# Logit layout with the head innermost, the mask penalty on ScalarE, and a straight-line GpSimd program

### What does this kernel compute?

```python
def _gat_conv(x, src, dst, W, al, ar, b, act):
    z = (x @ W).reshape(N, H, F)
    el = jnp.sum(z * al, axis=-1)
    er = jnp.sum(z * ar, axis=-1)
    e = jax.nn.leaky_relu(el[src] + er[dst], 0.2)
    m = jax.ops.segment_max(e, dst, num_segments=N)
    ex = jnp.exp(e - m[dst])
    s = jax.ops.segment_sum(ex, dst, num_segments=N)
    alpha = ex / s[dst]
    msg = z[src] * alpha[..., None]
    out = jax.ops.segment_sum(msg, dst, num_segments=N) + b
    return act(out)
```

### Which lines change?

The logits get the order (window, chunk, node, head), so one VectorE instruction of 600 elements adds both terms where three of 200 stood. The penalty of edges outside a node is computed by ScalarE from the one-hot `coh`, under two new semaphores (`keys_made`, `pen_made`; `ga_keys`, `ga_pen` in the path for overfull windows). The drain after a window's one-hots is dropped, and `dve_step` is raised in fewer and larger steps. One of four small copies in `tops` goes, since two tiles now share storage. ScalarE's evacuation of the sums reads with a stride. GpSimd's program has all 98 blocks written out instead of loops of three; each gather reads its indices straight from `row_idx` instead of a small tile that GpSimd copied four columns at a time.

```diff
-            e = er.rearrange("p (w j h) -> p w h j", j=WN, h=H)
-            for c in range(CH):
-                v.tensor_tensor(lg[:, 0:nw, c], bc(rows[:, :, c, F + 1:XC], 3, WN), e, ALU.add)
-            paced(d, step)
-            v.tensor_scalar(pen[:, 0:n, :], coh[:, par, 0:n, :], 1.0, BIG, ALU.subtract, ALU.mult)
+            e = er.rearrange("p (w j h) -> p w j h", j=WN, h=H)
+            v.tensor_tensor(lg[:, 0:nw], bc(rows[:, :, :, F + 1:XC], 3, WN), bc(e, 2, CH), ALU.add)
+            d.drain()
...
+            if pens is not None:
+                d.wait_ge(s("pen_made"), pens)
+            else:
+                d.wait_ge(s("ga_pen"), extra_pens)
...
-            for q in range(P // BQ):
+            for q in range(1, P // BQ):
                 v.tensor_copy(top_r[:, q, :], top_p[q * BQ:(q + 1) * BQ, :])
...
-                    one_hots(d, n % OHS, rec_sl[:, g, w, :], ckey[:, g, w * CH + c:w * CH + c + 1], c)
-                d.drain().then_inc(s("onehot_made"), 1)
+                    last = one_hots(d, n % OHS, rec_sl[:, g, w, :], ckey[:, g, w * CH + c:w * CH + c + 1], c)
+                last.then_inc(s("onehot_made"), 1)
...
                     for n in todo:
                         adjacency(b, n)
-                        d.sem_inc(s("dve_step"), 1)
+                    d.sem_inc(s("dve_step"), len(todo))
...
-                    paced(d, 1)
+                    d.drain().then_inc(s("dve_step"), 3)
...
+        def penalties(oh, out):
+
+            return act_(flat(out), flat(oh), ACT.Copy, scale=BIG, bias=-BIG)
...
                     todo = list(steps_of(layer, g))
+                    act.wait_ge(s("keys_made"), b * NG + (ng + keys_through(layer, g)))
+                    penalties(coh[:, g], pen).then_inc(s("pen_made"), 1)
                     for n in todo:
                         weigh(b, n)
...
-                act_(gst[:, g].rearrange("p h (w j) -> p w h j", j=WN), agg_sum.rearrange("p (w h j) -> p w h j", w=WG, h=H), ACT.Copy).then_inc(s("win_evac"), 1)
+                act_(gst[:, g], agg_sum.rearrange("p (n h) -> p h n", h=H), ACT.Copy).then_inc(s("win_evac"), 1)
...
-                    if k % IDX == IDX - AHEAD_IDX:
-                        following = k + AHEAD_IDX
-                        if following < BK:
-                            copy_indices(j, i, following)
-                        elif not last:
-                            copy_indices(j + 1, (i + 1) % RING, 0)
-                    if k % IDX == 0:
-                        wait_reg(pool, s("idx_here"), j * (BK // IDX) + (layer * NBLK * (BK // IDX) + k // IDX + 1))
                     g_.indirect_dma_start(ring[:, i, k * XC:(k + 1) * XC], None, table_d, bass.IndirectOffsetOnAxis(
-                        ap=idx_cur[:, i, k:k + 1], axis=0)).then_inc(gathered[i], 16)
+                        ap=row_idx[:, j * BK + k:j * BK + k + 1], axis=0)).then_inc(gathered[i], 16)
...
-            for it in (rounds(pool, NBLK // RING) if layer else range_from_one(pool, NBLK // RING)):
-                for i in range(RING):
-                    block(it * RING + i, i, it + uses_before[i], None if first(it) and i == 0 else former_uses(it, i))
...
+            for j in range(NBLK):
+                if layer == 0 and j == RING:
+                    pool.wait_ge(s("items_back"), 32)
+                block(j)
```

More of the change, by code:

```diff
@@ L156, in build @@
         row_idx = new(P, EC).bitcast(I32)
-        idx_cur = new(P, RING, BK).bitcast(I32)
         er_sb = new(NT, T, H)
@@ L170, in build @@
         pen = new(P, WG * CH, WN)
-        lg = new(P, WG, CH, H, WN)
+        lg = new(P, WG, CH, WN, H)
         top_e = new(P, TQ * BQ)
         top_q = new(P, TQ * BQ)
-        top_p = new(P, TQ)
-        top_r = new(BQ, P // BQ, TQ)
+        top_w = new(P, P // BQ, TQ)
+        top_p, top_r = top_w[:, 0], top_w[0:BQ]
         top_m = new(P, TQ)
@@ L312, in build @@
         for names in (
-            "dve_step hi_evacuated prep_step consts_made pool_const  idx_here msg_ready edges_loaded heads_loaded weights_loaded x_loaded rec_stored "
+            "dve_step hi_evacuated prep_step consts_made pool_const msg_ready edges_loaded heads_loaded weights_loaded x_loaded rec_stored "
             "ptr_rows_here ptr_back items_out items_back xT_loaded "
             "wgat_loaded el_psum table_made table_stored er_stored "
-            "onehot_made rows_weighted adj_psum adj_evacuated seg_evacuated ov_loaded ov_onehot ov_weighted ov_psum ov_added "
-            "ov_stored logits_made exp_made win_psum win_evac "
+            "onehot_made keys_made pen_made rows_weighted adj_psum adj_evacuated seg_evacuated ov_loaded ov_onehot ov_weighted ov_psum ov_added "
+            "ov_stored logits_made exp_made win_psum ga_keys ga_pen win_evac "
             "ga_loaded ga_top ga_topt ga_diag ga_topp ga_logits ga_exp ga_psum ga_added "
@@ L529, in win_sync @@
                     offs = known[g] if g in known else offsets(mybir.EngineType.SP, b, g)
-                    wait_reg(sp, s("msg_ready"), offs[WG] + layer * NBLK)
+                    wait_reg(sp, s("msg_ready"), (offs[WG] & 127) + layer * NBLK)
                     done = b * NG + (NGR * layer + g - NG + 1)
@@ L590, in keys_due, with keys_through @@
             return [x for x in range(NG) if g == (min(x, step_group(layer, x, 0)) if x in ADJ[layer] else x)]
+        def keys_through(layer, g):
+            order = [x for h in range(NG) for x in keys_due(layer, h)]
+            return order.index(g) + 1
         def records_done(layer, g):
@@ L796, in blocks_pool @@
             uses_before = [layer * len(range(i, NBLK, RING)) for i in range(RING)]
[L798 to L803, removed]
-                pool.sem_inc(s("msg_ready"), 1)
-            def copy_indices(j, i, k):
-                g_.tensor_copy(idx_cur[:, i, k:k + IDX], row_idx[:, bass.ds(j * BK + k, IDX)]).then_inc(s("idx_here"), 1)
@@ L810, in block, with store @@
[L810 to L814, removed]
+            def store(j):
+                i, uses = j % RING, j // RING + uses_before[j % RING]
+                pool.wait_ge(gathered[i], (uses + 1) * (16 * BK))
+                g_.dma_start(msg_d[j * BLK:(j + 1) * BLK, :].rearrange("(p k) f -> p (k f)", k=BK), ring[:, i]).then_inc(msg_stored[i], 16)
@@ L815, in block, with ready @@
+            def ready(j):
+                i, uses = j % RING, j // RING + uses_before[j % RING]
+                pool.wait_ge(msg_stored[i], (uses + 1) * 16)
+                pool.sem_inc(s("msg_ready"), 1)
+            def block(j):
+                i = j % RING
+                if j >= RING or layer:
+                    place = pool.value_load(pace_row[0:1, layer, j:j + 1], min_val=1, max_val=HEAD + 2 * NGR * STEPS + PER_BLOCK)
                 for k in range(BK):
-                    if place is not None and k % 2 == 0:
+                    if (j >= RING or layer) and k % 2 == 0:
@@ L826, in block @@
-                    g_.indirect_dma_start(ring[:, i, k * XC:(k + 1) * XC], None, table_d, bass.IndirectOffsetOnAxis(
-                        ap=idx_cur[:, i, k:k + 1], axis=0)).then_inc(gathered[i], 16)
[L828 to L834, removed]
@@ L836, in blocks_pool @@
-            copy_indices(0, 0, 0)
-            pool.wait_ge(s("table_stored"), 16 * (layer + 1))
-            if layer == 0:
-                for i in range(RING):
-                    block(i, i, 0, None if i == 0 else 0)
-                pool.wait_ge(s("items_back"), 32)
-            for it in (rounds(pool, NBLK // RING) if layer else range_from_one(pool, NBLK // RING)):
-                for i in range(RING):
-                    block(it * RING + i, i, it + uses_before[i], None if first(it) and i == 0 else former_uses(it, i))
@@ L845, in blocks_pool @@
[L845 to L850, removed]
+                    g_.indirect_dma_start(ring[:, i, k * XC:(k + 1) * XC], None, table_d, bass.IndirectOffsetOnAxis(
+                        ap=row_idx[:, j * BK + k:j * BK + k + 1], axis=0)).then_inc(gathered[i], 16)
@@ L852, in _ @@
+                    if j and k == BK // 8:
+                        store(j - 1)
+                    if j and k == BK // 2:
+                        ready(j - 1)
+            pool.wait_ge(s("table_stored"), 16 * (layer + 1))
+            for j in range(NBLK):
+                if layer == 0 and j == RING:
+                    pool.wait_ge(s("items_back"), 32)
+                block(j)
+            store(NBLK - 1)
+            ready(NBLK - 1)
         @block.gpsimd
@@ L1051, in one_hots @@
             v.tensor_scalar(col_oh[:, slot, c, :], iota_key, key, None, ALU.is_equal)
-            v.tensor_scalar(row_oh[:, slot, c, 2, :], iota_lo, rec[:, c * REC + 1:c * REC + 2], None, ALU.is_equal)
+            return v.tensor_scalar(row_oh[:, slot, c, 2, :], iota_lo, rec[:, c * REC + 1:c * REC + 2], None, ALU.is_equal)
         def keys(d, par, recs, wn, nw):
@@ L1061, in keys, with logits @@
```

(50 more changed lines are left out.)

### Where does the old version spend its time?

How to read it: one execution, slowest core, us unless ns; L and a number is a source line. 1 busy time by engine, 2 the same in 40 slices (tenths; PEclk the granted TensorE clock), 3 DMA queues, 4 the chain that set the end, 5 groups by cost and what they waited for, 6 DMA issues and landing times.

```text
span 6767.4 us, 120783 instructions
## 1 busy us (share of the span) xinstructions
PE 4241.0 (63%) x28861; PEld 2819.0 (42%) x28861; DVE 4197.1 (62%) x13512; ACT 2122.3 (31%) x5941; POOL 3514.8 (52%) x4137
## 2 busy tenths in 40 slices
PE   1666666666566674544555555554778888888875
PEld 1333333333333352222322223222567776776764
DVE  4888888888888864777777777777731111224444
ACT  0555555555555532333333333333200000000000
POOL 4788888887777505777887777877000000000000
PEclk9777677777777786666666666666889999999998
DMA  5555555556555523555555555555389898999976
GB/s 96 159 166 161 163 168 157 164 155 172 164 157 166 159 76 90 143 142 135 143 147 141 145 146 143 143 146 141 86 360 416 330 415 335 415 416 400 366 317 274
DMA packets 913170, 1390.70 MB, mean 205 GB/s; under 512 B 481527, under 2 KB 661905, under 8 KB 896598
## 3 DMA queue, kind: packets, MB, share of 16 engines
q1 hardware_dynamic: 576475, 878.02, 37.0%
q0 software_dynamic: 128976, 222.12, 13.8%
q10 hardware_dynamic: 207462, 287.87, 12.3%
HBM read 1014.17 MB, written 373.27 MB: 205 GB/s over the span
## 4 chain that ended last, share of the span: by engine, by line
DVE 36%; DMA 18%; PE 13%; issue 13%; DVEq 11%; POOL 5%; SPq 4%; POOLq 0%; ACT 0%; ACTq 0%
DMA arena<-adj_w_d 9%; DVE arena L1051 7%; POOL arena L826 5%; DMA arena<-adj_c_d 4%; DVEq L1065 3%; DVE arena L1074 3%; DVE arena L1052 3%; PE bank L1842 3%; PE bank L1843 3%; PE bank L1846 3%; DVE arena L1186 2%; DVE arena L1081 2%; DMA arena<-msg_d 2%; DVE arena L1137 2%; DVE arena L1101 2%
## 5 line engine op out<-in xcount | busy, mean ns | idle before, releaser
L826 POOL DMA_INDIRECT arena<-table_d,arena x3136 | 3166.8, 1010 | 1159.3 <-issue 934.6
L1692 PE MATMUL bank<-arena 128*128 128x500 f16 x3750 | 1293.1, 499 | 1486.0 <-DVE arena L1137 1031.1
L1692 PEld LDWEIGHTS bank<-arena 128*128 128x128 f16 x3750 | 436.8, 125 | 2121.3 <-issue 1602.6
L1977 ACT ACTIVATE arena<-arena 128x128 f16<-128x128 f16 x3750 | 1126.1, 398 | 92.0 <-DVEq L1152 81.2
L1842 PE MATMUL bank<-arena 125*128 125x250 f16 x3750 | 862.3, 275 | 173.4 <-DMA arena<-adj_w_d 128.2
L1843 PE MATMUL bank<-arena 125*128 125x250 f16 x3750 | 858.3, 274 | 0.0
L1713 PE MATMUL bank<-arena 128*65 128x40 f32 x7500 | 582.8, 250 | 350.4 <-ACT arena L2020 328.4
L1051 DVE TENSOR_SCALAR arena<-arena 128x500 f16<-128x500 f16 x1875 | 703.6, 375 | 140.6 <-issue 124.6
L1713 PEld LDWEIGHTS bank<-arena 128*65 128x65 f32 x7500 | 567.1, 162 | 453.7 <-ACT arena L2045 436.3
L2045 ACT ACTIVATE arena<-arena 128x600 f32<-128x600 f32 x250 | 175.8, 703 | 1804.2 <-DVEq L1188 1804.2
L1694 PE MATMUL bank<-arena 128*128 128x500 f16 x1875 | 647.0, 464 | 0.0
(11 more groups left out here) (262 smaller groups left out, 4227.7 us busy)
## 6 DMA issues: line engine op xcount, KB each, us to landing
arena<-adj_w_d SPq DMA_DIRECT2D x720, 625.0 KB, 10.6
arena<-adj_c_d SPq DMA_DIRECT2D x345, 625.0 KB, 11.4
adj_w_d<-arena ACTq DMA_DIRECT2D x125, 1250.0 KB
arena<-msg_d SPq DMA_DIRECT2D x1250, 103.5 KB
msg_d<-arena POOLq DMA_DIRECT2D x196, 552.0 KB, 3.3
adj_c_d<-arena ACTq DMA_DIRECT2D x125, 625.0 KB
arena<-table_d,arena POOLq DMA_INDIRECT x3136
arena<-in_edge_features ACTq DMA_DIRECT2D x625, 51.0 KB
```

The lines of the kernel that those rows point to most:

```text
L826: g_.indirect_dma_start(ring[:, i, k * XC:(k + 1) * XC], None, table_d, bass.IndirectOffsetOnAxis(ap=idx_cur[:, i, k:k + 1], axis=0)).then ...
L1692: mm(wb, lhsT=row_oh[:, slot, c, i, :], rhs=col_oh[:, slot, c, :], start=(c == 0 and i == 0), stop=(c == CH - 1 and i == 1))
L1977: last = act_(row_oh[:, slot, c, i, :], row_oh[:, slot, c, 2, :], ACT.Copy, scale=rec[:, c * REC + 2 + i:c * REC + 3 + i])
```

### How fast was the old version?

| | |
|---|---|
| median of three runs | 6788.65 us (6763.08 to 6792.3) |
| span of the profiled execution | 6767.4 us (its own time stands in no other record) |
| VectorE (DVE) busy | 4197.1 us, 62% |
| GpSimd (POOL) busy | 3514.8 us, 52% |
| TensorE (PE) busy | 4241.0 us, 63% |
| ScalarE (ACT) busy | 2122.3 us, 31% |

### What happened to the run time?

The kernel now needs 2.4% less time.

The kernel after takes 6613.84 us at the median (6605.53 to 6640.74, four runs), beside 6788.62 us before: a ratio of 0.9763, 95% interval 0.9734 to 0.9793, or 175 us less. The profiled execution spans 6603.7 us.

The account below looks back on a forecast made before the run. The prediction took VectorE to bound attention layer 0 and GpSimd's gathers layer 1. It took 165 us from layer 0, up to GpSimd's limit, and some 40 from layer 1: 205 off 6789, so 6585 us, range 6490 to 6710.

Parts of the forecast that it names:

- Who sets the pace before: Attention layers, about 2200 us each: VectorE sets the pace in the first, GpSimd's gathers in the second.
- The 50 us of slack: Layer 0 before the change: GpSimd had perhaps 50 us in hand beside VectorE.
- After the change GpSimd is the limit in both layers: Attention layers: GpSimd becomes the limit in layer 0 and stays it in layer 1, where VectorE waits more for rows.
- Layer 0 saves 165 us, as the index copies free about 140: Layer 0: 392 index copies at some 0.35 us free about 140 us; with GpSimd's slack, 165 us was taken.
- the copies' long times (up to 0.74 us): GpSimd's index copies in layer 0: VectorE's traffic stretched one to 0.74 us, others to 0.2; some 0.35 us each counted.
- Layer 1 saves 40 us: Layer 1: most index copies are short, 0.1 us saved each, some 40 us; VectorE's saving becomes waiting for rows.
- The sum of 205 us: Both attention layers: 165 us from layer 0 and some 40 us from layer 1, off 6789 us.
- VectorE saves 1.8 us a group, 225 us: VectorE's groups of about 18 us: additions, penalty, drains and small copy save 1.8 us, 225 over 125 groups if GpSimd follows.
- The penalty's 0.3 us is saved on VectorE: Each VectorE group: the penalty's 0.3 us goes to ScalarE, which has idle time.
- The written-out program might stall GpSimd, the strongest way to the other side: GpSimd's program, fetched once: 196 blocks stalling 2 us each eat 390 us, ending near 6970; slower by over 0.5%: 0.07.

### Why was the prediction nearly right?

The forecast was 6585 us, 205 us less than before; 175 us came, inside its range.

- **Who sets the pace before: right, by a thin margin.** VectorE in layer 0, GpSimd in layer 1. With GpSimd's new program alone under the old VectorE program, layer 1 lost 77 us, while in layer 0 GpSimd came to wait for VectorE (139 us in 1770) and gathered only 19 us faster. The 50 us of slack that I gave GpSimd in layer 0 it hadn't: with the new VectorE program alone its gathers there took 7.5 us less (2249.5 to 2242.0).
- **After the change GpSimd is the limit in both layers: right.** With two of sixteen gathers left out, the kernel after got 290 us faster. VectorE is close behind in layer 0: with 0.9 us more of its work a group the kernel was 60 to 70 us slower. With three additions put back instead of one it took the same time (ratio to before 0.9744, with one 0.9763).
- **Layer 0 saves 165 us, as the index copies free about 140: mis-sized.** It saved 106.1 us, counted to the first gather of layer 1, and little of it by the copies: with them put back, written out, the gathers of layer 0 took 14 us longer (2222.9 us against 2209.2). I took the copies' long times (up to 0.74 us) as time that goes with them. What stretched them was VectorE, as a copy took 322 ns beside its old program and 229 beside the new one; and it now stretches the gathers: 0.987 us on average with the old VectorE program and no copies, 1.045 us with the new one, which times 1568 gathers is 91 us in layer 0. I also took the gain as quicker gathering; 66 of the 106 us came after the last gather, because VectorE no longer trails behind, and my sum had no term for that.
- **Layer 1 saves 40 us: near by luck,** 51.8 us. The copies alone were worth 77 us there, not 40, and the new VectorE program cost the gathers some 25 us of it (0.994 us each without it, 1.012 with it).
- **The sum of 205 us: near, in part by luck.** Too much for the copies in layer 0 stood against a trail that I hadn't counted, too little for those in layer 1 against longer gathers.
- **VectorE saves 1.8 us a group, 225 us: mostly not cashed in.** With two of sixteen gathers left out, where VectorE is the limit of layer 0 again, it finished that layer 169 us earlier than in the kernel before. Part went into a wait for ScalarE's evacuations, 83 us in layer 0, that wasn't there (0.2 us before). What the dropped drains and the small copy bring wasn't tried apart.
- **The penalty's 0.3 us is saved on VectorE: wrong in effect.** Put back on VectorE at its old place it makes the kernel faster, 6550.69 us (0.967, 0.9649 to 0.9692), since the steps then fall otherwise against the gathers. Put back ahead of the one-hots it changes nothing (0.9751, with the kernel after at 0.9771 beside it), and an unused instruction at its old place does the same as the penalty (0.9678).
- **The written-out program might stall GpSimd, the strongest way to the other side: it didn't.** No gather of the kernel after waited over 0.3 us from 340 to 2210 and from 2700 to 4500 us. Written out with the copies kept, the kernel took 6702.36 us, with the old loops and copies 6689.56 us, the same within the intervals (0.992 and 0.9885). The gain on GpSimd is that of the copies alone.

The main cause of the outcome: two halves of about the same worth. Without index copies GpSimd's turn is shorter (that half alone 6682.42 us, a ratio of 0.9871), 77 us of it in layer 1, which GpSimd sets. With less VectorE work (329 us less busy in all) VectorE keeps up (that half alone 6689.56 us, 0.9885), most of it as a trail of 186 instead of 252 us behind layer 0. The gathers' own time, which rose from 1.016 to 1.045 us in layer 0, kept the rest.

### What carries over to other kernels?

Where VectorE and GpSimd run side by side, time taken from one can come back as longer instructions of the other: before counting a stretched instruction as saved, ask what stretched it, and what that will meet next. When an engine is near the limit with another close behind, look for the gain also behind its last instruction, where the slower one catches up. Before moving an instruction to an idle engine, check that the busy one is still the limit; here the best version leaves it where it was.

### What was not expected of the hardware?

A gather of 128 rows takes 0.94 us beside transposes and work from PSUM, and 1.1 to 1.5 us on average if it begins inside a 600-element VectorE step with two SBUF operands: then it ends 0.81 to 0.85 us behind the step's end (86 of 92 gathers in 800 us of the kernel after). One that began 0.05 us ahead of such a step took 0.94 us. The Trainium skill, SBUF — State Buffer, section "SBUF: two separate sides", says that whichever of the two engines starts first gets the pair for its whole instruction, and that the other blocks. The gathers agree; that VectorE waits in its turn these rows don't show, as the step that began 0.05 us behind that gather took 0.78 us, like the others.

The consequence is that a shift of a few tenths of a microsecond in VectorE's program, even by an instruction that does nothing, moved the whole kernel by 0.9% (0.9678 against 0.9771), and the attention layers by 80 us. Why a given shift leads to few or many held-up gathers was read from timelines and counts, and not tried beyond the three placements. Part of what the layers gain can be lost again where nothing was changed: the three later networks took 33 us longer in the profile of the kernel with the idle instruction, with 50 us at a granted clock of 0.52 (the 1.2 GHz level) where the kernel after had 0.93.
